# Turning the queries' weights in row 0 of the attention instead of in the setup

## What was changed

The setup loads and turns `wk` alone. `wq` is still loaded by the setup, at the same place in the queue, but into the two tiles `attn` that hold the attention's output later. It is turned and split in step -1, behind K0 and before XT1, in the way in which `wv` and `wo` are turned. The loads of `wv` and `wo` are issued by the attention's block, once `wq` has landed, instead of by the setup's. Q0 waits for the low parts of `wq`.

```diff
-        raw_late = {"wv": [rows[c // TPB][:, c % TPB, 0:D] for c in range(KB)],
+        raw_late = {"wq": [attn[c // TPB][:, c % TPB, :] for c in range(KB)],
+                    "wv": [rows[c // TPB][:, c % TPB, 0:D] for c in range(KB)],
...
-        LATE_NAMES = ("wv", "wo")
+        LATE_NAMES = ("wq", "wv", "wo")
         late_banks = [*O, *PT]
+        TURNED_AT = {"XT1": "wq", "K1": "wv", "V1": "wo"}
         def late_block(name, k):
-            return 2 * KB + LATE_NAMES.index(name) * KB + k
+            return KB + LATE_NAMES.index(name) * KB + k
...
         @block.sync
...
+            sp.wait_ge(w_in["wq"], 16 * KB)
+            for n in ("wv", "wo"):
+                src = a[f"L0_xattn_{n}_w"].rearrange("(f p) d -> p f d", p=P)
+                for f in range(KB):
+                    sp.dma_start(raw_late[n][f], src[:, f]).then_inc(w_in[n], 16)
             steps(step)
...
         @block.scalar
...
-                        if at_start(i) and what in ("K1", "V1"):
-                            split_high("wv" if what == "K1" else "wo")
+                        if at_start(i) and what in TURNED_AT:
+                            split_high(TURNED_AT[what])
                         if what != "R" or "A" not in stages(i):
                             evacuate(what, i, p)
...
         @block.vector
...
-                            if at_start(i) and what in ("K1", "V1"):
-                                split_low("wv" if what == "K1" else "wo")
+                            if at_start(i) and what in TURNED_AT:
+                                split_low(TURNED_AT[what])
...
         @block.tensor
...
                 pe.wait_ge(w_in[name], 16 * KB)
                 for k in range(KB):
                     f = late_block(name, k)
-                    if name == "wo":
+                    if name != "wq":
                         pe.wait_ge(w_lo_done, f - KB + 1)
...
-                        if at_start(i) and what in ("K1", "V1") and not part:
-                            turn_weights("wv" if what == "K1" else "wo")
-                        if at_start(i) and what == "V0" and not part:
-                            pe.wait_ge(w_lo_done, 3 * KB)
+                        if at_start(i) and what in TURNED_AT and not part:
+                            turn_weights(TURNED_AT[what])
+                        if at_start(i) and what in ("Q0", "V0") and not part:
+                            pe.wait_ge(w_lo_done, (2 if what == "Q0" else 3) * KB)
                         filling(what, part, i, p)
...
 def weights_setup(...):
-        names = ("wk", "wq")
+        names = ("wk",)
...
-            sp.wait_ge(w_in["wq"], 16 * KB)
-            for n, blocks in raw_late.items():
-                src = a[f"L0_xattn_{n}_w"].rearrange("(f p) d -> p f d", p=P)
-                for f in range(KB):
-                    sp.dma_start(blocks[f], src[:, f]).then_inc(w_in[n], 16)
+            src = a["L0_xattn_wq_w"].rearrange("(f p) d -> p f d", p=P)
+            for f in range(KB):
+                sp.dma_start(raw_late["wq"][f], src[:, f]).then_inc(w_in["wq"], 16)
```

More of the change, by code:

```diff
@@ L182, in attention_phase @@
         xn2T = sb("xn2T", [P, TPB, KB, P])
+        attn = [sb(f"attn{p}", [P, TPB, D]) for p in range(2)]
         def load_first(sp, what):
@@ L215, in attention_phase @@
         least = [sb(f"least{p}", [P, 2]) for p in range(2)]
-        attn = [sb(f"attn{p}", [P, TPB, D]) for p in range(2)]
         rsum = sb("rsum", [P, TPB * HPB])
```

## The computation

```python
def proj(x, w, b):
    y = x @ w.T + b                       # w is (512, 512); 16 heads of 32
    return y.reshape(B, S, NHEAD, HEAD_DIM).transpose(0, 2, 1, 3)
Q = proj(layernorm(x), wq_w, wq_b)        # x, ctx: (16, 256, 512)
K = proj(ctx, wk_w, wk_b)
V = proj(ctx, wv_w, wv_b)
scores = where(causal, einsum('bhqd,bhkd->bhqk', Q, K) * scale, -inf)
attn = softmax(scores)
out = einsum('bhqk,bhkd->bhqd', attn, V).reshape(B, S, D) @ wo_w.T + wo_b
x = x + tanh(g_xattn[0]) * out
x = x + tanh(g_ffn[0]) * expert_ffn(layernorm(x))   # 8 experts, each takes its top 1024 tokens
```

## The kernel as it stood

| | before |
|---|---|
| median of 3 runs | 2279.85 us (2279.57 to 2283.48) |
| profiled execution: time, span | 2283.31 us, 2281.5 us |
| TensorE matmul busy | 2164.3 us (95% of the span) |
| VectorE, ScalarE busy | 1409.8 us, 1241.5 us |
| mean granted TensorE clock | 0.975 |
| TensorE busy from 0 to 23.16 us (setup) | 7.32 us |
| TensorE busy from 23.16 to 28.57 us | 1.83 us |
| TensorE busy from 28.57 to 36.23 us | 5.09 us |
| TensorE busy from 60 to 150 us | 87.81 us of 90.00 |
| TensorE busy from 150 to 300 us | 149.51 us of 150.00 |

### Its profile

How to read it: one execution, slowest core, us unless ns; L and a number is a source line. 1 busy time by engine, 2 the same in 40 slices (tenths; PEclk the granted TensorE clock), 3 DMA queues, 4 the chain that set the end, 5 groups by cost and what they waited for, 6 DMA issues and landing times. The chain is left out here.

```text
span 2281.5 us, 37389 instructions
## 1 busy us (share of the span) xinstructions
PE 2164.3 (95%) x12327; PEld 1872.4 (82%) x12327; DVE 1409.8 (62%) x3395; ACT 1241.5 (54%) x2349; POOL 409.6 (18%) x375
## 2 busy tenths in 40 slices
PE   5999999999999962999999999999999999999997
PEld 5999999999999861788888888888888888888886
DVE  3455545555555457757757757757757757757654
ACT  3566666666666522546546546546546546546543
POOL 1222332222322121002102102102102102102102
PEclk9899999999999975999999999999999999999999
DMA  5345444454444311135335334335324334424414
GB/s 157 91 112 141 121 114 119 118 140 121 118 116 118 102 67 47 61 98 125 76 101 125 79 98 125 85 92 125 91 86 125 93 88 121 94 87 121 97 51 97
DMA packets 147728, 236.27 MB, mean 104 GB/s; under 512 B 21312, under 2 KB 54224, under 8 KB 147536
## 3 DMA queue, kind: packets, MB, share of 16 engines
q1 hardware_dynamic: 132880, 199.50, 30.1%
q0 software_dynamic: 14656, 34.37, 8.3%
HBM read 149.77 MB, written 33.69 MB: 80 GB/s over the span
## 5 line engine op out<-in xcount | busy, mean ns | idle before, releaser
L1863 PE MATMUL bank<-w_hi,h_hi 128*128 128x512 f32 x1024 | 401.8, 392 | 3.3 <-DVE w_lo L1634 3.3
L1863 PE MATMUL bank<-w_hi,h_lo 128*128 128x512 f32 x1024 | 398.9, 390 | 0.0
L1863 PE MATMUL bank<-w_lo,h_hi 128*128 128x512 f32 x1024 | 398.8, 389 | 0.0
L1853 PE MATMUL bank<-x_hi,w_hi 128*128 128x512 f32 x896 | 355.3, 397 | 12.4 <-DVE x_lo L1573 7.8
L1853 PE MATMUL bank<-x_hi,w_lo 128*128 128x512 f32 x896 | 350.2, 391 | 0.0
L1853 PE MATMUL bank<-x_lo,w_hi 128*128 128x512 f32 x896 | 349.8, 390 | 0.0
L523 DVE CUSTOM_DVE_ANT_0 E<-bank,mask 128x128 f32<-128x128 f32 (+1 forms) x512 | 162.2, 354 | 211.4 <-PE bank L695 209.1
L494 ACT ACTIVATE ET<-bank 128x384 f32<-128x384 f32 x256 | 124.2, 485 | 203.5 <-PE bank L704 203.3
L1863 PEld LDWEIGHTS bank<-w_hi,h_hi 128*128 128x128 f32 x1024 | 192.4, 188 | 44.8 <-DVE h_lo L1642 5.7
L1863 PEld LDWEIGHTS bank<-w_hi,h_lo 128*128 128x128 f32 x1024 | 192.3, 188 | 40.1
L1863 PEld LDWEIGHTS bank<-w_lo,h_hi 128*128 128x128 f32 x1024 | 192.4, 188 | 38.8
(11 more groups left out here) (238 smaller groups left out, 4638.6 us busy)
## 6 DMA issues: line engine op xcount, KB each, us to landing
w_raw<-in_L_ffn_W SPq DMA_DIRECT2D x256, 256.0 KB, 2.7
w_raw<-in_L_ffn_W SPq DMA_DIRECT2D x64, 512.0 KB, 5.0
K_stacked<-KT_hi SPq DMA_DIRECT2D x256, 64.0 KB, 2.5
Q_stacked<-QT_hi SPq DMA_DIRECT2D x256, 64.0 KB, 2.0
token_rows<-rows SPq DMA_DIRECT2D x16, 520.0 KB, 3.0
cin<-in_ctx SPq DMA_DIRECT2D x16, 512.0 KB, 4.9
xin<-in_x SPq DMA_DIRECT2D x16, 512.0 KB, 4.3
K_stacked<-KT_lo SPq DMA_DIRECT2D x128, 64.0 KB, 2.4
```

The lines of the kernel that those rows point to most:

```text
L1853: ins = pe.matmul(ACC[at][:, :], l[:, k, :], r[:, x, k, :], start=(at in OPEN and i == 0), stop=(i == 5), skip_group_check=True)
L1863: return pe.matmul((R, Q)[th][t][:, :], x[s % RING][:, cols], w[s % RING][:, :], start=(m == 0 and n == 0), stop=(m == HB - 1 and n == 2))
```

## Measured

The kernel needs nearly the same time, 0.16% less.

| | before | after |
|---|---|---|
| median of 20 runs each, taken together | 2282.83 us (2278.74 to 2290.19) | 2279.01 us (2274.50 to 2285.07) |
| ratio of the runs, 95% interval | | 0.9984 (0.9976 to 0.9992) |
| profiled execution: time, span | 2283.31 us, 2281.5 us | 2277.26 us, 2275.5 us |
| mean granted TensorE clock | 0.975 | 0.977 |

The change makes the kernel faster by about 3.7 us (0.0016 of 2282.83; 1.8 to 5.5 by the interval). The interval leaves out a gain of nothing, and the gain is under 0.2%. The forecast was a gain of 4.9 us and a time of 2275.0 us, in a range of 2272 to 2279.

What follows compares the result with a forecast made beforehand. Before TensorE's steady stretch from 60 us, a chain was taken to bound the kernel, not a busy engine. Starting 7.4 us earlier, less 2.5 us of Q0's slip, gains 4.9: 2279.85 - 4.9, about 2275 us, range 2272 to 2279.

Steps and rivals of the forecast that it cites:

- TensorE's steady stretch only moves, and keeps the lead: From 60 us on TensorE hardly pauses (149.51 of 150.00 us busy); an earlier begin counts, and nothing later absorbs the lead.
- the small loads are the next gate, at 15.7 us: Setup's end: the output's bias lands last, so the attention starts at about 15.7 instead of 23.1 us, 7.4 us earlier.
- Q0 slips by 2.5 us for VectorE's splits: Step -1: VectorE splits four banks before XT1's low part; Q0 waits for all of it and slips by about 2.5 us.
- the rest of the attention's first step only shifts: Step -1: loads of wv and wo still start when wq has landed, stacking begins earlier, TensorE still ends the step.
- room for the turning: Step -1, behind K0: TensorE can turn the queries' weights, since before Q0 it already waits 2.57 us for XT1's low part.

## Afterwards

### Why the prediction named the cause and missed the size

The main cause of the faster kernel is the earlier start of the attention. With the turning and splitting of the queries' weights out of the setup, VectorE's first statistics of the attention started at 15.58, 16.14 and 17.19 us in three traces, where they started at 23.10 before: 6.8 us earlier in the mean. Of that, 2.5 us go to the splitting between K0 and Q0 (the first halves of the keys' and of the queries' projection of the first batch row) and 1.5 us to a lower TensorE clock in Q0. The rest, 2.8 us in the mean of the three traces, is still there at the first masked scores (3.45, 3.03 and 1.86 us) and at the last normalised row (3.49, 3.16 and 1.83 us). The timed gain, 3.7 us (1.8 to 5.5), agrees with it.

- **That TensorE's steady stretch only moves, and keeps the lead.** Right for the change itself, as the numbers above show. With the weights turned ahead of K0, too, the lead was 7.43 us at the scores and 7.60 us at the last normalised row, and the kernel took 5.5 us less than before (3.7 to 7.5). It did not hold in every run: with TensorE's idle time before Q0 filled with transposes, a lead of 3.06 us at the scores was 1.16 us at the last normalised row.
- **That the small loads are the next gate, at 15.7 us.** Right in kind: in each of five traces with the weights turned in the attention, it began 0.7 us after the last small load, the output's bias, had landed. The size was off twice. The 0.7 us from the landing to the first instruction were left out, and one trace's landing time was taken as fixed, where it came between 14.9 and 16.7 us. The mean start of three traces was 16.3 us, 0.6 us later than forecast. Before the change this scatter was hidden, because the setup waited for the queries' weights anyway (first statistics at 23.10, 23.09 and 23.21 us in three traces with the old setup).
- **That Q0 slips by 2.5 us for VectorE's splits.** Right: from the first statistics to Q0 it took 13.13 us before, and 15.69, 15.54 and 15.67 us after. With the splits moved ahead of K0 it took 11.41 us.
- **That the rest of the attention's first step only shifts.** This step failed. TensorE's idle time before Q0, 2.57 us, was called room for the turning. The 16 transposes took 1.75 us of TensorE's time, but VectorE's four splits put off the low part that Q0 waits for by 2.4 us (it began 3.01 us after the keys' low part, where it was 0.61), so that the wait grew from 2.57 to 3.22 us. Behind it the granted clock fell to 1.2 GHz for most of Q0 (0.50 of full speed from 31.88 to 35.08 us in the first trace), and Q0 took 4.43 or 4.44 instead of 2.93 us, in three traces of three. With that gap filled with transposes Q0 took 2.92 us; with a gap of 4.4 us made in the kernel before, Q0 took 5.13 us. The Trainium skill, "TensorE: Matmul & The Clock Gate", section "What's actually happening", shows two states of the clock, 1.2 and 2.4 GHz, and says that the gate is set by how busy the engine has been recently. The rows agree, with matmuls of 0.41 us at one level and 0.28 us at the other. The 1.5 us are a loss of lead at Q0. That they are lost in the whole time is not shown: the kernel with the gap filled measured 0.9983 of the time before, the kernel without the filling 0.9984.
- **The time itself.** The forecast of 2275.0 us was 4.0 us too low. Of these, 3.0 us are the base: the three runs of before had a median of 2279.85 us, and twenty had 2282.83. About 1.0 us is the gain, 3.8 us between the medians against the 4.85 subtracted. The range was cut at 2279 with the base taken as exact, although its three runs spanned 3.9 us. The gain that was forecast lies inside the measured interval of 1.8 to 5.5 us, so that it fell short is read from the traces (a lead of 2.8 us) and not shown by the times.

That idle time before Q0 can bring the clock down was shown, by filling it and by lengthening it. What decides in the narrow case is open: 3.17 us of idle time in the kernel before left the clock up in one trace, 3.22 us in the kernel after did not in three, and the work ahead of the gap differed as well. Open, too, is why rows 0 and 1 ran at a lower clock with the gap filled: they did so in the run with 3.17 us of idle time as well, where nothing was filled. That the bias is the gate was read from five traces, and not tried by taking that wait away.

### What to carry to other kernels

When work is moved out of a setup into a pipeline's first step, place it where the engine that splits or evicts it has nothing else on the chain. Here the same 16 transposes and splits cost 2.5 us and a clock fall between K0 and Q0, and none of either ahead of K0 in the one trace taken; the timed gains, 3.7 us (1.8 to 5.5) and 5.5 us (3.7 to 7.5), still overlap. Idle time of TensorE in front of a product isn't free room: count what a longer wait does to the granted clock behind it, and check whether a clock that is saved there is still saved some rows later. A gain of 0.2% needs a base of more than three runs.

### What the runs showed of the hardware

- A clock kept up at one place can fall at the next. With the gap before Q0 filled, Q0 took 1.5 us less, but rows 0 and 1 ran at lower granted clocks (0.54 in a stretch in which the kernel after had 0.74), and by the third normalisation the kernel was 0.6 us behind a trace of the kernel after that had begun at nearly the same time. That filling caused the fall is not shown: with 3.17 us of idle time in the kernel before, Q0 ran at the full clock and the like stretch at 0.60 though nothing was filled, and with the weights turned ahead of K0, Q0 ran at the full clock and the like stretch at 0.74.
- Transposes alone were followed by the higher clock. With the weights turned ahead of K0, TensorE did nothing but transposes from 17.44 to 22.68 us, and K0's matmuls took 0.28 us from 22.91 on; in the kernel before, with 3.58 us of idle time ahead of XT0 and K0, they took 0.41 us until 31.92.
- One and the same load of 256 KB, issued at 6.30 us in each launch, landed 8.6 to 10.4 us later, while the loads of the context and of the input (512 KB each), of the queries' weights (four of 256 KB) and of the values' bias (256 KB) were under way.
